# First expert chunk from 32-bit products, and two stepped states instead of three in half of a state-space layer

**Profiler page.** The page is one execution under the profiler, slowest core; times in us unless marked ns, Lnnn a source line. Parts: engine busy times, 40 slices in busy tenths (PEclk is TensorE's granted clock), DMA queues, the critical chain, the costliest instruction groups (busy, mean ns, idle before and its releaser), DMA issues.

```text
span 832.5 us, 16133 instructions
## 1 busy us (share of the span) xinstructions
PE 770.7 (93%) x6535; PEld 682.0 (82%) x6535; DVE 473.3 (57%) x955; ACT 372.8 (45%) x844; POOL 316.2 (38%) x275
## 2 busy tenths in 40 slices
PE   9889898989899999999999899899999999999457
PEld 7675776567789999999986677789999999987345
DVE  0271779998563332333357765575655657453975
ACT  0231248743265666555422399444454544413120
POOL 0430013992454444444115633443444544201530
PEclk9896999999999999999999999999999999999559
DMA  9700050000005451321050000103232222000000
GB/s 345 254 1 2 1 203 0 1 0 1 1 1 209 155 181 57 102 102 52 2 212 17 1 2 2 58 1 130 77 117 112 77 76 77 2 1 1 4 4 28
DMA packets 13288, 55.55 MB, mean 67 GB/s; under 512 B 2752, under 2 KB 4498, under 8 KB 9246
## 3 DMA queue, kind: packets, MB, share of 16 engines
q1 hardware_dynamic: 13214, 54.51, 17.9%
HBM read 53.93 MB, written 0.58 MB: 65 GB/s over the span
## 4 chain that ended last, share of the span: by engine, by line
PE 74%; DVE 16%; ACT 5%; issue 3%; POOL 1%; DVEq 0%; ACTq 0%; POOLq 0%
PE PS L455 71%; DVE bc L1744 3%; PE PS L825 1%; DVE bc L1691 1%; PE PS L661 1%; ACT bc L1280 1%; DVE st L1462 1%; DVE xn L1483 1%; PE PS L472 1%; POOL rstd L1031 1%; DVE h L1564 1%; DVE bc L1972 1%; DVE bc L1966 1%; DVE bc L1962 1%; DVE bc L1983 1%
## 5 line engine op out<-in xcount | busy, mean ns | idle before, releaser
L455 PE MATMUL PS<-bc_r 128*128 128x272 f32 (+1 forms) x1608 | 313.4, 289 | 4.7 <-DVE w_in L1897 3.1
L455 PEld LDWEIGHTS PS<-bc_r 128*128 128x128 f32 (+1 forms) x1608 | 256.4, 189 | 6.8 <-POOL ring_r L1112 3.4
L455 PE MATMUL PS<-bc_r,ring_r 128*128 128x272 f32 x784 | 225.4, 290 | 0.0
L455 PE MATMUL PS<-bc 32*32 32x68 f32 (+11 forms) x1966 | 134.2, 309 | 24.7 <-DVE bc L1989 14.3
L455 PEld LDWEIGHTS PS<-bc_r,ring_r 128*128 128x128 f32 x784 | 148.7, 190 | 0.0
L455 PEld LDWEIGHTS PS<-bc 32*32 32x32 f32 (+8 forms) x1966 | 92.7, 148 | 58.5 <-DVE bc L1989 16.0
L1084 POOL TENSOR_TENSOR ring_r<-ring,bc_r 128x512 fp32r<-128x512 f32 x64 | 87.8, 1375 | 96.5 <-ACT bc_r L1296 95.5
L1112 POOL TENSOR_TENSOR ring_r<-ring,bc_r 128x768 fp32r<-128x768 f32 x44 | 82.1, 1868 | 103.4 <-ACT bc_r L1385 99.9
L1780 DVE TENSOR_TENSOR bc_r<-w_in,bc_r 128x544 fp32r<-128x544 f32 x64 | 48.3, 758 | 118.0 <-ACT bc_r L1318 117.8
L455 PE MATMUL PS<-ring_r,bc_r 128*128 128x272 f32 x512 | 100.2, 291 | 3.8 <-POOL ring_r L1084 2.8
L455 PEld LDWEIGHTS PS<-ring_r,bc_r 128*128 128x128 f32 x512 | 81.6, 191 | 4.4 <-issue 4.4
(11 more groups left out here) (250 smaller groups left out, 988.2 us busy)
## 6 DMA issues: line engine op xcount, KB each, us to landing
ring<-ws_dram SPq DMA_DIRECT2D x11, 1536.0 KB, 6.5
ring<-ws_dram SPq DMA_DIRECT2D x16, 1024.0 KB, 4.9
bc<-w_cat_dram SPq DMA_DIRECT2D x1, 3080.0 KB, 14.4
bc<-weight_row SPq DMA_DIRECT2D x8, 272.0 KB, 5.3
bc<-w_o_dram SPq DMA_DIRECT2D x2, 1024.0 KB, 13.2
ring<-w_all_dram SPq DMA_DIRECT2D x8, 256.0 KB, 5.3
bc<-patches_dram SPq DMA_DIRECT2D x6, 272.0 KB, 4.2
w_in<-w_in_dram SPq DMA_DIRECT2D x1, 1024.0 KB, 5.8
```

The source lines that it names most:

```text
L455: return nc.tensor.matmul(dst, lhsT, rhs, start=start, stop=stop)
```

**Starting point.**

| What | Value |
|---|---|
| time, median of 3 runs | 829.71 us (826.81 to 830.4) |
| profiled execution, its own time | 834.28 us |
| its span in the trace | 832.5 us |
| mean granted TensorE clock | 0.956 |
| TensorE (PE) busy | 770.7 us, 93% |
| VectorE (DVE) busy | 473.3 us, 57% |
| ScalarE (ACT) busy | 372.8 us, 45% |
| GpSimd (POOL) busy | 316.2 us, 38% |
| chain that ended last | PE 74%, DVE 16%, ACT 5% |

**Task.**

```python
# layer 1 mixer: 512 channels, 16 states, 17 steps
A_d = jnp.exp(delta[..., None] * A);  Bx = x_conv * x_conv
def step(h, inp):
    a_t, bx_t, c_t = inp
    h = a_t * h + bx_t[..., None]
    y = c_t * jnp.sum(h, axis=-1)
    return (h, y)
...
# layer 1 experts: 8 experts, hidden 1024, two active
scores = jax.nn.relu(jnp.einsum('bsd,de->bse', x, Wr) + br)
...
h = jax.nn.relu(jnp.einsum('bsd,edh->ebsh', x, W1) + b1[:, None, None, :])
y = jnp.einsum('ebsh,ehd->ebsd', h, W2) + b2[:, None, None, :]
...
# layer 2 experts: the first 4 of 8 experts, hidden 1408, two active
weights = jax.nn.softmax(logits, axis=-1)
top_w, top_idx = jax.lax.top_k(weights, K)
top_w = top_w / jnp.sum(top_w, axis=-1, keepdims=True)
...
h = jax.nn.silu(jnp.einsum('td,edh->teh', xf, w1)) * jnp.einsum('td,edh->teh', xf, w3)
y = jnp.einsum('teh,ehd->ted', h, w2)
```

**Patch.** State-space layer: in chunks 2 and 3 GpSimd steps two states instead of three and then adds the two planes into one; VectorE scans 14 states instead of 13; TensorE adds 15 planes a chunk instead of 16. In both expert stages the up projection of chunk 0 multiplies the raw 32-bit weights with xT, without the split; only the down part of that chunk's weights is rounded and subtracted. In the second stage, besides, chunk 0 comes ahead of the routing products, and the filler products between those go; the exponential becomes a power of e on GpSimd; ScalarE calls Silu once on a scrap value before the stage and converts one chunk of weights, not four, ahead of the evictions of xT; softmax, ranking and weights move two chunks later, and the transposed weights from units 8 to 10 to units 12 to 14.

```diff
--- before.py
+++ after.py
@@ -34,7 +34,7 @@
 ROT = 32
 INNER = 4
 STATE = 16
-STEPPED = (3, 3)
+STEPPED = (3, 2)
 SCANNED = [STATE - STEPPED[c // 2] for c in range(INNER)]
 SCAN0 = [sum(SCANNED[:c]) for c in range(INNER + 1)]
 RINGS = 8
@@ -86,6 +86,7 @@
     parts["token"] = np.broadcast_to(np.arange(TOK), (128, TOK))
     parts["first"] = (p[:, None] % BATCH) * SEQ
     parts["mhalf"] = np.full((128, 1), -0.5)
+    parts["euler"] = np.full((128, 1), np.e)
     inv = (1.0 / 10000.0 ** (np.arange(0, DH2, 2, dtype=np.float32) / DH2)).astype(np.float32)
     ang = np.outer(t, inv[(2 * np.arange(32)) % 32]).astype(np.float32)
     parts["cos2"] = np.cos(ang).T[p % 32]
@@ -649,7 +650,7 @@
 
                     g = c // 2
                     pe.wait_ge(sem("m_hp"), g + 1)
-                    for n in range(STEPPED[g]):
+                    for n in range(STEPPED[g] if g == 0 else 1):
                         last = plane_sum(c, stepped[g][:, 2 * n + c % 2, :], first + n)
                     if c < INNER - 1:
                         last.then_inc(sem("m_y_ps"), 1)
@@ -669,7 +670,7 @@
                 stepped_sums(1, SCANNED[1])
                 scanned_sums(2, range(SCANNED[2]))
                 scanned_sums(3, range(5))
-                stepped_sums(2, SCANNED[2])
+                stepped_sums(2, STATE - 1)
                 stepped_sums(3, 5)
                 scanned_sums(3, range(5, 9), STEPPED[1])
                 pe.wait_ge(sem("m_t1"), 3)
@@ -734,12 +735,20 @@
 
                 def up1(C):
 
+                    if C == 0:
+                        pe.wait_ge(sem("ld_g0"), 16)
+                        w = raw1[:, 0, 0:KD * 128].rearrange("p (k m) -> p k m", k=KD)
+                        for s in range(2):
+                            for k in range(KD):
+                                last = mm(PS[:, s, 0:HALF], w[:, k, :], half(xT[:, k, :], s), k == 0, k == KD - 1)
+                        last.then_inc(sem("moe_z"), 1)
+                        return
                     pe.wait_ge(sem("w_lo"), C + 1)
                     if C >= 2:
                         pe.wait_ge(sem("f1_f"), C - 1)
                     w = [v[:, C % RING1, 0:KD * 128].rearrange("p (k m) -> p k m", k=KD) for v in (hi1, lo1)]
                     for s in range(2):
-                        if C == 0:
+                        if C == 1:
                             pe.wait_ge(sem("moe_x"), s + 1)
                         for k in range(KD):
                             for a, b in PARTS:
@@ -865,19 +874,29 @@
             if stop >= 6:
                 norm_T("n2f")
                 pe.wait_ge(sem("ld_f1"), 96)
-                for i in range(TILES):
-                    for c in range(KD):
-                        last = mm(PS[:N[i], 7, 8 * i:8 * i + E2], xT[:, c, T0[i]:T0[i] + N[i]], w_gate[:, c, :],
-                                  c == 0, c == KD - 1)
-                    if i < TILES - 1:
-                        keep_busy(5, 1)
-                last.then_inc(sem("moe_sc"), 1)
+
+                def route2():
+
+                    for i in range(TILES):
+                        for c in range(KD):
+                            last = mm(PS[:N[i], 7, 8 * i:8 * i + E2], xT[:, c, T0[i]:T0[i] + N[i]], w_gate[:, c, :],
+                                      c == 0, c == KD - 1)
+                    last.then_inc(sem("moe_sc"), 1)
 
                 def up2(C, s):
 
                     u = 2 * C + s
-                    if u < 2:
-                        pe.wait_ge(sem("moe_x"), u + 3)
+                    if C == 0:
+                        if s == 0:
+                            pe.wait_ge(sem("ld_g0"), 16 * (C1 // RING1 + 1))
+                        for j in range(2):
+                            w = raw2[:, 0, KD * 128 * j:KD * 128 * (j + 1)].rearrange("p (k m) -> p k m", k=KD)
+                            for k in range(KD):
+                                last = mm(PS[:, 2 * s + j, 0:HALF], w[:, k, :], half(xT[:, k, :], s), k == 0, k == KD - 1)
+                        last.then_inc(sem("moe_z"), 1)
+                        return
+                    if C == 1:
+                        pe.wait_ge(sem("moe_x"), s + 3)
                     if s == 0:
                         pe.wait_ge(sem("w_lo"), C1 + C + 1)
                     if u >= 2:
@@ -889,10 +908,10 @@
                             for a, b in PARTS:
                                 last = mm(PS[:, 2 * (u % 2) + j, 0:HALF], w[a][:, k, :], half(xs2[:, KD * b + k, :], s),
                                           k == 0 and a == b, k == KD - 1 and a == LO)
-                    if u == 8:
+                    if u == 12:
                         pe.wait_ge(sem("moe_rw"), 2)
-                    if 8 <= u <= 10:
-                        tiles = range(2 * (u - 8), min(2 * (u - 7), TILES))
+                    if 12 <= u <= 14:
+                        tiles = range(2 * (u - 12), min(2 * (u - 11), TILES))
                         last = weight_row(E2, tiles, [2 * (u % 2)] * 2)
                     last.then_inc(sem("moe_z"), 1)
 
@@ -908,6 +927,8 @@
                     if C < C2:
                         up2(C, 0)
                         up2(C, 1)
+                    if C == 0:
+                        route2()
                     if C >= LAG2:
                         down2(C - LAG2)
                 back(2)
@@ -1070,8 +1091,14 @@
                     for t in range(1, SEQ):
                         link(nc.gpsimd.tensor_tensor(now(t), now(t), now(t - 1), ALU.mult))
                         ins = nc.gpsimd.tensor_tensor(now(t), now(t), b_t(t), ALU.add)
-                        if t < SEQ - 1:
+                        if t < SEQ - 1 or g == 1:
                             link(ins)
+                    if g == 1:
+                        for n in range(1, STEPPED[1]):
+                            ins = nc.gpsimd.tensor_tensor(st1[:, 0:2 * TOK], st1[:, 0:2 * TOK],
+                                                          st1[:, 2 * n * TOK:2 * (n + 1) * TOK], ALU.add)
+                            if n < STEPPED[1] - 1:
+                                link(ins)
                     ins.then_inc(sem("m_hp"), 1)
                     pool.wait_ge(sem("m_hp"), g + 1)
             if stop >= 4:
@@ -1081,7 +1108,8 @@
                     pool.wait_ge(sem("w_hi"), q + 1)
                     if q == 1:
                         pool.wait_ge(sem("moe_x"), 2)
-                    nc.gpsimd.tensor_tensor(lo1[:, q % RING1, :], raw1[:, q % RING1, :], as_f32(hi1[:, q % RING1, :]),
+                    r = slice(1 * KD * 128 if q == 0 else 0, W1C)
+                    nc.gpsimd.tensor_tensor(lo1[:, q % RING1, r], raw1[:, q % RING1, r], as_f32(hi1[:, q % RING1, r]),
                                             ALU.subtract).then_inc(sem("w_lo"), 1)
                 rstd_of("n2")
             if stop >= 5:
@@ -1106,10 +1134,15 @@
                 rstd_of("n2f")
                 pool.wait_ge(sem("norm_xn"), nth("n2f", TILES - 1))
                 for q in range(C2):
+                    if q == PREP2:
+                        pool.wait_ge(sem("moe_d"), 2)
+                        nc.gpsimd.tensor_tensor(rsc[:ROWS, :, 0:E2], bc(const("euler")[:ROWS, :].unsqueeze(1), [ROWS, TILES, E2]),
+                                                rsc[:ROWS, :, 0:E2], ALU.pow).then_inc(sem("moe_e"), 1)
                     pool.wait_ge(sem("w_hi"), C1 + q + 1)
                     if q == 1:
                         pool.wait_ge(sem("moe_x"), 4)
-                    nc.gpsimd.tensor_tensor(lo2[:, q % RING2, :], raw2[:, q % RING2, :], as_f32(hi2[:, q % RING2, :]),
+                    r = slice(2 * KD * 128 if q == 0 else 0, W2C)
+                    nc.gpsimd.tensor_tensor(lo2[:, q % RING2, r], raw2[:, q % RING2, r], as_f32(hi2[:, q % RING2, r]),
                                             ALU.subtract).then_inc(sem("w_lo"), 1)
                     if q in ZEROED and stop >= 7:
                         z = ZEROED.index(q)
@@ -1293,7 +1326,8 @@
                     act.wait_ge(sem(f"ld_g{q // LOADED % 4}"), 16 * (q // RING1 + 1))
                     if q >= RING1:
                         down1_over(act, q - RING1)
-                    A(hi1[:, q % RING1, :], raw1[:, q % RING1, :], ACT.Copy).then_inc(sem("w_hi"), 1)
+                    r = slice(1 * KD * 128 if q == 0 else 0, W1C)
+                    A(hi1[:, q % RING1, r], raw1[:, q % RING1, r], ACT.Copy).then_inc(sem("w_hi"), 1)
 
                 act.wait_ge(sem("sum_ps"), nth_sum("m", TILES - 1))
                 for q in range(PREP1):
@@ -1382,7 +1416,8 @@
                     act.wait_ge(sem(f"ld_g{q // LOADED % 3}"), 16 * (C1 // RING1 + q // RING2 + 1))
                     if q >= RING2:
                         down2_over(act, q - RING2)
-                    A(hi2[:, q % RING2, :], raw2[:, q % RING2, :], ACT.Copy).then_inc(sem("w_hi"), 1)
+                    r = slice(2 * KD * 128 if q == 0 else 0, W2C)
```

(23 more changed lines are left out.)

**After the run.** Faster: a run takes 1.0% less time than it did.

The changed kernel takes 822.88 us (median of 4 runs, 820.02 to 823.63) against 830.06 us before (826.81 to 830.55): a ratio of 0.9896 with a 95% interval of 0.9858 to 0.9933. By the medians it is 7.2 us shorter, where 5.2 us were forecast; the ratio's interval, 5.6 to 11.8 us, holds both its own value (8.6 us) and that of the medians.

A forecast was written before the change was run, and what follows sets the result against it. TensorE was taken to set the pace, standing still at the state-space layer's end and both expert entries. Terms -0.5 - 1.7 - 1.2 - 1.8 = -5.2 us gave 824.5 us, range 820.5 to 828.3.

The forecast's parts named there:

- what is saved at the entries reaches the end: Both expert stages: chunks behind each entry run TensorE-bound, so time saved at the entry should shorten the whole kernel.
- State-space layer, forecast -0.5 us: End of the state-space layer: TensorE adds two planes fewer, VectorE gets two scans more; the end moves by -0.5 us.
- 2.6 us of scans against a lead of 2: State-space layer: two more scans of 1.28 us cost VectorE 2.6 us; it was estimated about 2 us ahead.
- off the path: State-space layer: GpSimd's work was said not to affect the time; no size given.
- First expert stage, forecast -1.7 us: First experts' entry: 32-bit products need only xT, so routing ends near 227.8 instead of 229.5, -1.7 us.
- xT at 222.4 and 2.0 us of products: First experts' entry: xT estimated ready at 222.4, then four 32-bit products on TensorE taking 2.0 us.
- its 227.8: First experts' entry: forecast moment at which routing ends, 229.5 before.
- forecast -1.2 us up to the restart: Second experts' entry: xT about 1 us sooner, table load off the path; restart near 540 instead of 541.25.
- -1.8 from the later ranking: Second experts: ranking and weights move to later chunks, where a down projection gives TensorE cover; -1.8 us.
- a hold that the forecast named but did not take off: Second experts' entry: a subtraction held 1.84 us, listed among what led to the restart at 541.25.
- The forecast's way to slower: Both scans land in full; second stage's restart held 2 us longer, eating the first's gain: about 833 us; slower 0.07.

The follow-up runs named there:

- the late ranking alone: Kernel before with only the second expert stage's softmax, ranking and weights two chunks later, transposed weights in units 12 to 14; run once, 831.6 us.
- the fourth difference held: Changed kernel with GpSimd's fourth difference of weights in the first expert stage held until VectorE ended the ranking; 823.75 us, ratio 0.9900 to before.

**Why the prediction was right, and where its terms were off.**

The kernel became 7.2 us faster by its medians (830.06 to 822.88 us; ratio 0.9896, 0.9858 to 0.9933); 5.2 us were forecast, from 829.7 to 824.5. The main cause is two independent gains, both on TensorE's path: 2.9 us in the state-space layer and about 4 us in the second expert stage, read from the traces. With the state-space part of the change alone the kernel took 829.08 against 832.62 us (ratio 0.9964, 0.9940 to 0.9987), with the second stage's part alone 828.65 against 832.62 us (ratio 0.9950, 0.9929 to 0.9971); the first expert stage added 0.7 us in the one pair of traces and was not run by itself. The forecast held that what is saved at the entries reaches the end, since behind them TensorE sets the pace. For the second stage that came true; in the first stage most of it was lost on the way. That the sum came out within 2 us is partly luck: the state-space layer gained 2.4 us more than forecast, the first stage 1.0 less.

- State-space layer, forecast -0.5 us, measured -2.9 to -3.0. The mechanism was right: two planes fewer on TensorE, two scans more on VectorE. The sum was not: 2.6 us of scans against a lead of 2 put the last scan 0.6 us behind the moment at which TensorE came to it before, so by these terms the end would have moved by +0.6 and not by -0.5. Both terms were mis-sized. The lead was put at 2 us, but in the trace before the last scan ended at 204.8 and TensorE came to its last two planes only at 208.7. And two scans of 1.26 us cost VectorE just 0.7 us at its end: two multiplications that run while GpSimd steps took 0.7 to 0.9 us in the four traces with this part, 1.1 to 1.3 in the three without, and pauses became fewer. So GpSimd, which the forecast put "off the path", had a share in it: its steps there cover 128 columns in place of 192 (0.65 in place of 0.89 us for an addition), though no run shows that this alone is the reason. TensorE's last long stretch began 1.6 us sooner and was 12 records, 2.5 us, shorter, and three planes instead of two at its end gave about 1 us back.
- First expert stage, forecast -1.7 us, measured -0.7 (213.6 to 212.9 us). Up to the end of the routing products it gained more than forecast, 3.3 us, because the products of the first chunk no longer follow TensorE's wait of 2.8 us (1.9 in the three other traces with the old stage) and run at the full clock (eight records in 2.1 us, where twelve took 2.9 at the lower level). The forecast's own terms came near: xT at 222.4 and 2.0 us of products, and then 2.0 us of routing products, which is what they took in both traces, make 226.4; its 227.8 leaves 3.4 us for them. The step that failed was to carry the end of the routing products straight to the end of the stage. VectorE's ranking behind them came to lie on GpSimd's run of differences (the subtractions that make the low parts of the weights), and operations of 0.2 us took 1.0 to 1.2 us: the ranking took 7.0 us instead of 3.7, TensorE waited 2.9 us for the split behind it, and then ran 3.4 us at a granted clock of 0.56, an estimated loss of 1.5 us. With GpSimd's fifth difference held until the ranking was done, the ranking took 3.4 us, TensorE's wait fell to 0.9 us, the clock stayed up, and the stage took 209.8 us; 1.7 us of these 3.1 are shorter waits, the rest is about what the clock had cost. The Trainium skill ("GPSIMD Engine Reference", section "1. Specifications") says that GpSimd's way to SBUF is shared with VectorE and that they contend in VectorE's two-port modes or with two SBUF inputs; the trace agrees: the reduction with one input kept its 0.20 us amid the differences, the operations with two took 0.99 and 1.21. An operation with one tensor input and constants took 1.02 us; whether it ran in a two-port mode the trace doesn't show.
- Second expert stage, forecast -1.2 us up to the restart (TensorE's next products behind its wait for the routing) and -1.8 from the later ranking, measured -1.5 and -2.8 between traces in which the clock stayed up. With the late ranking alone the stretch from the restart to the stage's first addition fell from 201.8 to 199.0 us; 2.1 us of that are three waits of TensorE (0.23, 1.27 and 0.61 us) that are gone, the other 0.7 us are busy time: the same 1573 records took 197.7 us in place of 198.4. The restart came sooner for the reasons given: xT ready 0.7 us sooner, no table load on the way, and VectorE's subtraction no longer held for 1.84 us, a hold that the forecast named but did not take off. Why it escapes GpSimd is timing: GpSimd's differences are nearly over when it comes (0.33 us).
- In the profiled pair the second stage shows 3.6 us, not 4.3, since the granted clock fell behind the restart in both and cost the changed kernel more: 180 records took 24.3 us there and 22.8 with the second stage's part alone, where it stayed up.
- The forecast's way to slower, both scans in full and a later restart of the second stage, did not come: the routing scores arrive later, but the chunk of 32-bit products ahead of them fills that time. TensorE stood idle 1.53 us in front of the restart, 2.0 before.

**What to carry to other kernels.**

Where one engine adds what another makes, read the distance at the end of the stage (last scan ended, last sum begun) before pricing work that moves from one to the other: here it was 3.9 us, where 2 were assumed, and two more scans took 0.7 of it. And when a change brings a chain of small VectorE operations forward, look what GpSimd does in that very time: here a run of seven of its operations stretched those with two inputs from 0.2 to 1.0 or 1.2 us. Making GpSimd pause where its results are not yet needed gave the stage 3.1 us back in one trace, about half of it because the clock stayed up; a pause one difference sooner only moved TensorE's wait (2.9 to 3.3 us).

**What the runs showed of the hardware.**

- VectorE operations of 0.2 us took 0.98 to 1.21 us amid GpSimd differences of about 1.25 us each (8.69 us for seven), if they had two inputs from SBUF, and so did operations with one tensor input and constants (1.02 and 1.17 us); reductions did not (0.20). With GpSimd paused all of them took 0.18 to 0.20.
- The power of e on GpSimd took 3.52 us for 119x20 elements, where ScalarE's exponential took 0.22; it cost nothing there, for its result is needed two chunks later, and the stretch from the restart took 199.0 us with either:

```profile
529.84 3.52 POOL L1139 TENSOR_TENSOR misc<-cst,misc 119x20 f32<-119x20 f32 x1
```

- Behind an idle time of TensorE of 1.5 to 3.3 us the granted clock fell towards its lower level (1.2 GHz) for some microseconds in some traces and not in others, with the same instructions around it: behind the second stage's restart in three traces of seven. In the first stage it fell behind 2.92 us with the whole change and stayed at 1.00 behind 3.27 us with the fourth difference held.
